# One stream of adjacency chunks over four buffers, a shorter ring of transposed tiles, own staging for the exchange

## What was changed

Both kinds of chunk go through one list and one ring of four buffers (nat). In range 0 chunks still alternate between two of them, since the other two stage the prologue. A chunk is loaded as soon as the last tile of the older chunk in its buffer is transposed. The exchange has two tiles of its own (rows_sb, res_sb), and the last layernorm uses m_sb and sq. The adjT ring has six buffers instead of eight, VectorE runs three tiles ahead instead of five, and hop-only tiles of a range are spread over steps 24 to 63 instead of 32 to 63.

```diff
@@ constants @@
-RING = 8
+RING = 6
 SPLIT = 2
 SQR = 4
-LEAD = 5
-HOP_START = 32
+LEAD = 3
+HOP_START = 24
 KEPT_BACK = 12
 SPLIT_V = (1, 3)
+NAT = 4
+EARLY = 2 * NC
@@ Plan @@
+    def add_chunk(self, block, col):
+        n = len(self.chunks)
+        buf = n % 2 if n < EARLY else n % NAT
+        older = [m for m, ch in enumerate(self.chunks) if ch.buf == buf]
+        if older:
+            assert self.tiles[self.chunks[older[-1]].last].v == V - 1
+            self.chunks[older[-1]].then = n
+        self.chunks.append(Chunk(block, col, buf, len(older), len(self.tiles)))
...
-            upto = len(units) * max(0, at + 1 - HOP_START) // (RANGE - HOP_START)
-            for b, c, w in units[placed:upto]:
-                self.hop(self.tile(b, c, w, True, step), step, 1 if rg + q // 2 >= NC else b % 2)
-            placed = upto
+            for n in range(placed, due[at]):
+                b, c, w = units[n]
+                ends = next(i for i in range(RANGE) if due[i] > n + V - 1 - w)
+                self.hop(self.tile(b, c, w, True, step), step, 1 if ends >= turned_over else b % 2)
+            placed = due[at]
@@ buffers @@
-        nat_g = [sb(f"nat_g{n}", [P, C, CW // A]) for n in range(2)]
-        nat_h = [sb(f"nat_h{n}", [P, C, CW // A]) for n in range(2)]
+        nat = [sb(f"nat{n}", [P, C, CW // A]) for n in range(NAT)]
...
+        rows_sb, res_sb = sb("rows_sb", [P, CW]), sb("res_sb", [P, CW])
...
-        def mid_tiles(c):
-            return in_g if c == NC - 1 else in_h
...
-        f_res, f_t, f_o = in_g[0:2], in_g[2:4], in_g[4:6]
+        f_res, f_t, f_o = ([t[:, :] for t in three] for three in (m_sb, sq[0:2], sq[2:4]))
@@ sync: load_cols @@
-                t = mid_tiles(c)
-                if c < NC - 1:
-                    sp.wait_ge(turned, max([v.n for v in tiles if v.hop_only and v.chunk == last_hop_chunk[c]], default=-1) + 1)
-                    sp.wait_ge(klo_rd, NC)
-                    sp.wait_ge(q_kept, DMA * 2 * (NC - 1))
+                if c == 0:
                     sp.wait_ge(xT_kept[0], DMA * NC // 2)
                     sp.wait_ge(xT_kept[1], DMA * NC // 2)
-                else:
-                    sp.wait_ge(turned, gates[-1].n + 1)
-                sp.dma_start(t[0], xT_dram[:, col_at(c)]).then_inc(cols_in, DMA)
+                sp.wait_ge(x1_kept, DMA * c)
+                sp.wait_ge(y_rd, 2 * c)
+                sp.dma_start(rows_sb[:, :], xT_dram[:, col_at(c)]).then_inc(cols_in, DMA)
@@ sync: loop @@
-                    if t.v == V - 1 and t.chunk + 2 < len(plan.chunks[t.hop_only]):
-                        if not t.hop_only or plan.chunk_range[t.chunk + 2] == plan.chunk_range[t.chunk]:
-                            sp.wait_ge(turned, t.n + 1)
-                            load_chunk(sp, t.hop_only, t.chunk + 2, (0, 1))
+                    if t.v == V - 1 and (n := plan.chunks[t.chunk].then) >= 0:
+                        sp.wait_ge(turned, t.n + 1)
+                        load_chunk(sp, n, (0, 1))
+                if step == RANGE - 1:
...
+                    load_chunk(sp, EARLY + 2, (0, 2, 1, 3))
+                    load_chunk(sp, EARLY + 3, (0, 2, 1, 3))
...
-                for n in range(2):
-                    if (c := at_mid(f"first{n}", step)) is not None and c < NC - 1:
-                        sp.wait_ge(x1_kept, DMA * (c + 1))
-                        sp.wait_ge(y_rd, 2 * (c + 1))
-                        load_chunk(sp, True, [i for i, r in enumerate(plan.chunk_range) if r == c + 1][n])
@@ scalar: next_chunk @@
-                n = t.chunk + 2
-                if t.v == V - 1 and n < len(plan.chunks[t.hop_only]):
-                    if not t.hop_only or plan.chunk_range[n] == plan.chunk_range[t.chunk]:
-                        act.wait_ge(turned, t.n + 1)
-                        load_chunk(act, t.hop_only, n, (2, 3))
+                n = plan.chunks[t.chunk].then
+                if t.v == V - 1 and n >= 0:
+                    act.wait_ge(turned, t.n + 1)
+                    load_chunk(act, n, (2, 3))
@@ vector: turn @@
-                nat, came = (nat_h, h_in) if t.hop_only else (nat_g, g_in)
+                ch = plan.chunks[t.chunk]
                 if t.v == 0:
-                    dve.wait_ge(came[t.chunk % 2], A * DMA * (t.chunk // 2 + 1))
+                    dve.wait_ge(nat_in[ch.buf], A * DMA * (ch.use + 1))
```

More of the change, by code:

```diff
@@ L25 @@
 DMA = 16
-RING = 8
+RING = 6
 SPLIT = 2
 SQR = 4
-LEAD = 5
-HOP_START = 32
+LEAD = 3
+HOP_START = 24
 KEPT_BACK = 12
 SPLIT_V = (1, 3)
+NAT = 4
+EARLY = 2 * NC
 MID = dict(evac0=-3, deg=0, evac1=1, deg_rd=1, cols=0, dinv=2, upd=3, relu=4, beta=4, rows=5, stat1=6, inv1=6,
            norm1a=8, norm1b=9, gamma=9, affine=10, stat2=12, inv2=12, norm2a=14, norm2b=15, ya=16, yb=17, x1=16,
-           yhi=18, ylo=18, keep=19, yt=20, yadd=21, first0=24, first1=28)
+           yhi=18, ylo=18, keep=19, yt=20, yadd=21)
 HALVES = (range(KT // 2), range(KT // 2, KT))
@@ L57 @@
 @dataclass
+class Chunk:
+    block: int
+    col: int
+    buf: int
+    use: int
+    first: int
+    last: int = -1
+    then: int = -1
+@dataclass
 class Visit:
@@ L71, in __init__ @@
         self.hops_of, self.tiles_of = [], []
-        self.chunks = ([], [])
-        self.chunk_range = []
+        self.chunks = []
         self.kept = []
@@ L86, in tile @@
     def tile(self, block, col, v, hop_only, step):
-        stream = self.chunks[hop_only]
         if v == 0:
[L89 to L92, removed]
+            self.add_chunk(block, col)
+        chunk = next(n for n in reversed(range(len(self.chunks))) if (self.chunks[n].block, self.chunks[n].col) == (block, col))
+        t = Tile(len(self.tiles), block, col, v, chunk, hop_only)
+        self.chunks[chunk].last = t.n
         self.tiles.append(t)
@@ L114, in add_range @@
         placed = 0
+        turned_over = V * 2 * (NC - rg)
+        due = [max(0, at + 1 - HOP_START) * len(units) // (RANGE - HOP_START) for at in range(RANGE)]
         for at in range(RANGE):
@@ L194, in build, with part @@
         mv = sb("mv", [P, KT, 2])
[L196 to L200, removed]
+        def part(whole, i):
+            return whole[:, 4 * i:4 * i + 4, :].rearrange("p a b -> p (a b)")
+        in_h = [part(nat[2 + n // 4], n % 4) for n in range(8)]
         p_x, p_xT, p_mT = in_h[0:2], in_h[2:4], in_h[4]
@@ L217, in build @@
             "const_in", "made", "vec_ps", "vec_done", "wt_ps", "wt_rd", "wg_ps", "wg_rd")
-        g_in, h_in = sems("g_in0", "g_in1"), sems("h_in0", "h_in1")
+        nat_in = sems(*(f"nat_in{n}" for n in range(NAT)))
         k_in, m_in, q_in = sems("k_in0", "k_in1"), sems("m_in0", "m_in1"), sems("q_in0", "q_in1")
@@ L265, in pairs, with load_chunk @@
             return t.rearrange("p (w t) -> p w t", w=2)
-        def load_chunk(eng, hop_only, n, parts=(0, 2, 1, 3)):
-            block_, col = plan.chunks[hop_only][n]
-            nat, came = (nat_h if hop_only else nat_g)[n % 2], (h_in if hop_only else g_in)[n % 2]
+        def load_chunk(eng, n, parts):
+            ch = plan.chunks[n]
             for a in parts:
-                src = adj[block_ * RB:(block_ + 1) * RB, col * CW + a * (CW // A):col * CW + (a + 1) * (CW // A)]
-                eng.dma_start(nat[a * BLK:(a + 1) * BLK, :, :],
-                              src.rearrange("(c s) w -> s c w", s=BLK)).then_inc(came, DMA)
+                src = adj[ch.block * RB:(ch.block + 1) * RB, ch.col * CW + a * (CW // A):ch.col * CW + (a + 1) * (CW // A)]
+                eng.dma_start(nat[ch.buf][a * BLK:(a + 1) * BLK, :, :],
+                              src.rearrange("(c s) w -> s c w", s=BLK)).then_inc(nat_in[ch.buf], DMA)
         def at_mid(name, step):
@@ L306, in last_use @@
             return max(t.hop for t in gates[rg * RANGE:(rg + 1) * RANGE] if t.col == c)
-        last_hop_chunk = [max(i for i, r in enumerate(plan.chunk_range) if r == rg) if rg in plan.chunk_range else -1
-                          for rg in range(NC)]
         @block.sync
@@ L339, in load_cols @@
             def load_cols(c):
-                t = mid_tiles(c)
-                if c < NC - 1:
-                    sp.wait_ge(turned, max([v.n for v in tiles if v.hop_only and v.chunk == last_hop_chunk[c]], default=-1) + 1)
-                    sp.wait_ge(klo_rd, NC)
-                    sp.wait_ge(q_kept, DMA * 2 * (NC - 1))
+                if c == 0:
                     sp.wait_ge(xT_kept[0], DMA * NC // 2)
                     sp.wait_ge(xT_kept[1], DMA * NC // 2)
-                else:
-                    sp.wait_ge(turned, gates[-1].n + 1)
-                sp.dma_start(t[0], xT_dram[:, col_at(c)]).then_inc(cols_in, DMA)
+                sp.wait_ge(x1_kept, DMA * c)
+                sp.wait_ge(y_rd, 2 * c)
+                sp.dma_start(rows_sb[:, :], xT_dram[:, col_at(c)]).then_inc(cols_in, DMA)
                 for a in range(A):
                     src = x[c * CW + a * (CW // A):c * CW + (a + 1) * (CW // A), :].rearrange("(k r) d -> r k d", r=BLK)
```

(44 more changed lines are left out.)

## What the kernel has to compute

```python
# x: (8192, 128) f32, adj: (8192, 8192) f32, sparse and symmetric in pattern, not in values
# layer 0: gated message passing
messages = x @ W_msg + b_msg
q, k = messages @ W_q, messages @ W_k
probs = sigmoid(q @ k.T / sqrt(128) + gate_bias)
aggregated = (probs * adj * adj) @ messages
u = relu(concatenate([x, aggregated], 1) @ W_upd + b_upd)
x1 = layernorm(x + (layernorm(u) * gamma + beta))
# layer 1: graph convolution with the same adj
a_hat = adj + eye(8192)
d = rsqrt(a_hat.sum(-1))
h = ((a_hat * d[:, None] * d[None, :]) @ x1) @ W + b
out = layernorm(x1 + relu(h))
```

## Where the time went without the edit

| | |
|---|---|
| median of three runs (lowest, highest) | 2912.93 us (2908.44, 2913.75) |
| the profiled execution | 2913.92 us, its span 2912.0 us |
| mean granted TensorE clock | 0.949 |
| TensorE matmuls busy | 2616.8 us (90%), 8326 matmuls |
| VectorE / ScalarE / GpSimd busy | 1714.6 (59%) / 1463.0 (50%) / 2092.8 us (72%) |
| DMA | 588.29 MB, mean 202 GB/s |

### Profiler output for the unedited kernel

The page is one execution under the profiler, slowest core; times in us unless marked ns, Lnnn a source line. Parts: engine busy times, 40 slices in busy tenths (PEclk is TensorE's granted clock), DMA queues, the critical chain, the costliest instruction groups (busy, mean ns, idle before and its releaser), DMA issues. The chain is left out here.

```text
span 2912.0 us, 26379 instructions
## 1 busy us (share of the span) xinstructions
PE 2616.8 (90%) x8326; PEld 1579.8 (54%) x8326; DVE 1714.6 (59%) x1873; ACT 1463.0 (50%) x1668; POOL 2092.8 (72%) x1817
## 2 busy tenths in 40 slices
PE   7889979998999899979998899989999989998664
PEld 4555545654665466546665565645555546654433
DVE  5555757665756665656666465655656545556553
ACT  4555655564556454644456444554444645533333
POOL 4666686786878677867878677787776877776554
PEclk9999989999999999989999999999999999999887
DMA  9888999889978997799989999798998786689993
GB/s 229 216 210 216 235 227 210 192 198 232 233 178 205 242 226 173 183 233 218 204 173 239 207 214 192 180 211 186 220 212 180 178 210 167 137 182 240 214 206 75
DMA packets 494688, 588.29 MB, mean 202 GB/s; under 512 B 18387, under 2 KB 453334, under 8 KB 494550
## 3 DMA queue, kind: packets, MB, share of 16 engines
q1 hardware_dynamic: 269974, 288.53, 45.6%
q10 hardware_dynamic: 224576, 298.09, 43.0%
HBM read 548.54 MB, written 38.01 MB: 201 GB/s over the span
## 5 line engine op out<-in xcount | busy, mean ns | idle before, releaser
L789 PE MATMUL lg<-q_sb,k_sb 128*128 128x512 f32 x3072 | 1011.7, 465 | 95.4 <-DVE sq L944 92.8
L944 DVE TENSOR_TENSOR sq<-lg,sq 128x1024 f32<-128x1024 f32 x512 | 622.2, 1215 | 791.8 <-ACT lg L618 791.3
L618 ACT ACTIVATE lg<-lg,gb_col 128x1024 f32<-128x1024 f32 x512 | 556.7, 1087 | 920.6 <-PE lg L789 895.8
L804 PE MATMUL acc<-sq,m_sb 128*128 128x512 f32 x2048 | 994.9, 609 | 0.0
L444 POOL TENSOR_TENSOR adj_lo<-adjT,adj_hi 128x1024 fp32r<-128x1024 f32 x256 | 605.7, 2376 | 388.4 <-ACT adj_hi L625 388.1
L789 PEld LDWEIGHTS lg<-q_sb,k_sb 128*128 128x128 f32 x3072 | 590.5, 193 | 450.2 <-issue 224.8
L937 DVE STREAM_TRANSPOSE adjT<-nat_g 128x1024 f32<-128x1024 f32 x512 | 627.2, 1229 | 211.1 <-DMA nat_g<-in_adj 203.2
L438 POOL TENSOR_TENSOR degp<-degp,adjT 128x512 f32<-128x512 f32 x496 | 636.1, 1283 | 96.2 <-DVE adjT L937 53.9
L440 POOL TENSOR_TENSOR degp<-degp,adjT 128x512 f32<-128x512 f32 x496 | 635.4, 1281 | 38.9
L804 PEld LDWEIGHTS acc<-sq,m_sb 128*128 128x128 f32 x2048 | 400.0, 197 | 366.8 <-issue 333.8
L614 ACT ACTIVATE sq<-adjT 128x1024 f32<-128x1024 f32 x512 | 538.2, 1051 | 18.7 <-issue 8.4
(11 more groups left out here) (98 smaller groups left out, 722.8 us busy)
## 6 DMA issues: line engine op xcount, KB each, us to landing
nat_g<-in_adj SPq DMA_DIRECT2D x260, 512.0 KB, 8.4
nat_g<-in_adj ACTq DMA_DIRECT2D x252, 512.0 KB, 6.8
nat_h<-in_adj SPq DMA_DIRECT2D x172, 512.0 KB, 9.9
nat_h<-in_adj ACTq DMA_DIRECT2D x116, 512.0 KB, 9.6
k_sb<-k_split ACTq DMA_DIRECT2D x56, 1024.0 KB, 10.2
m_sb<-messages ACTq DMA_DIRECT2D x56, 512.0 KB, 9.4
y_s<-y_split SPq DMA_DIRECT2D x21, 512.0 KB, 12.6
k_split<-k_sb SPq DMA_DIRECT2D x8, 1024.0 KB, 5.4
```

The source lines that it names most:

```text
L618: nc.scalar.activation(lg[g % 2][:, :], lg[g % 2][:, :], ACT.Sigmoid, bias=gb_col[:, :], scale=float(D) ** -0.5).then_inc(probs, 1)
L789: last = nc.tensor.matmul(lg[g % 2][:, bank(slot)], k_sb[j % 2][:, kp, tile_at(2 * t.v + slot)], q_sb[:, qp, bank(h)], start=(kp == 0 and ...
L804: last = nc.tensor.matmul(acc[:, bank(h)], m_sb[j % 2][:, tile_at(2 * t.v + slot)], sq[g % SQR][:, bank(slot)], start=(at in (0, V) and sl ...
L944: nc.vector.tensor_tensor(sq[g % SQR][:, :], lg[g % 2][:, :], sq[g % SQR][:, :], ALU.mult).then_inc(gated, 1)
```

## Measured

Run time went down by 2.4%.

The changed kernel takes 2841.62 us (median of four runs, 2838.96 to 2845.16), against 2910.68 us (four runs) for the kernel before, taken with it. The ratio is 0.9764, with a 95% interval of 0.9746 to 0.9783, so it is faster by about 69 us. The time lies in the range that was given, 18.6 us above the predicted 2823 us.

The account below looks back on a forecast made before the run. The prediction took TensorE to bound most of the span, with dips from lack of buffering. It summed 2913 - 100 (gate buffers) - 10 (tail) + 20 (ring and lead) = 2823 us, range 2750 to 2915 us.

Parts of the forecast that it names:

- TensorE sets the pace, and the dips come from late chunks: Most of the span: TensorE is the limit; 1200-1300 us loses about 28 us while VectorE waits 25.2 us for gate chunks.
- The dips are a lack of buffering, and two more gate buffers give 100 us: Ranges 1 to 7: four gate buffers, not two; waits cost about 225 us, 150 without range 0, 100 expected back.
- The ring of six and the lead of three cost 20 us: On GpSimd, which frees ring slots and makes the low parts: less slack left behind it, charged at 20 us.
- The earlier hop start only spreads the demand: Hop-only tiles: starting them earlier only spreads the demand; no term in the sum.
- The tail gives 10 us: Tail: 240 GB/s in 2600-2700 us is a full queue; two chunks more ahead save at most about 2 x 8.5 us, counted 10.

## Afterwards

### Why the total was close and the terms were not

The main cause of the measured gain is that the loads of the adjacency chunks are waited for less: VectorE's waits for them fell from 321.2 to 103.4 us. Its largest part comes from the shorter ring and lead, which were counted as a cost and alone make the kernel 54 us faster. Three parts of the change gain, and one takes part of it back. Built up from the kernel before, with ratios times 2911 us: the ring of six with a lead of three alone gives -54 us (2862.4 us measured); the exchange's staging apart, with the hop-only chunks refilled as soon as a buffer is free, gives -38 us more (2819.1 us, with two buffers for each kind of chunk and the hop from step 32); the hop start at 24 gives -25 us (2799.6 us); the one stream over four buffers gives +48 us (2841.6 us). Each step compares two ratios whose intervals are 0.2 to 0.3% wide on either side, so it is good to about 10 us, and each holds for this order of steps. They sum to -69 us.

**TensorE sets the pace, and the dips come from late chunks.** This held. In 1200-1300 us, in both kernels a stretch of range 4, it went from 231 to 302 matmuls. The sum of the waits does not rank kernels, though: the kernel before with only ScalarE's loads issued earlier has 161.9 us of them and takes 2799.8 us, with only the shorter ring and lead it has 114.3 us and takes 2862.4 us.

**The dips are a lack of buffering, and two more gate buffers give 100 us.** This step failed, though ranges 2 to 6 did become 101.7 us shorter. The gate chunks did not get four buffers to themselves; they share them with the hop-only chunks. With two buffers for gate chunks and two for hop-only ones, those ranges took 1572.8 us, against 1575.6 us in the changed kernel. The sum also put range 0 at a third of the 203.2 us of gate waits, where the trace has 49.3 us, a quarter. The two buffers of the kernel before were served late instead: ScalarE issued its two of a chunk's four loads a median 11.0 us after the buffer was free, where SyncE took 0.4 us. Moving only ScalarE's loads of chunks up to two steps earlier, in the kernel before, gave 2799.8 us, a gain of 111 us, more than the whole change. Whether four buffers would have hidden these late loads in the kernel before, with its ring of eight and lead of five, is not shown; no run has that. The Trainium skill, DMA: Bandwidth & Descriptors, section on the anatomy of one DMA, says that a DMA's semaphore wait happens on the sequencer that issues it, before dispatch. The trace agrees: two loads that wait for the same transposes were issued at 403.53 and 419.32 us by two engines.

**The ring of six and the lead of three cost 20 us.** This term had the wrong sign: they gave 54 us. In ranges 1 to 5 the gain is in steps 16 to 24: they took 167.7 us before, 126.3 us with ring and lead alone and 125.4 us in the changed kernel, and VectorE's waits for chunks in them fell from 50.5 to 0.4 us and none. How the lead does this is not shown. It is also the distance between the transpose that frees a buffer and ScalarE's squaring, behind which its loads stand, and a lead of three cut the delay from 11.0 to 3.1 us. But the same 3.1 us with a lead of five left these steps at 160.1 us and won in steps 24 to 40 instead. GpSimd did not become the limit. VectorE waited once for a ring slot that GpSimd held before, and the changed kernel lists no such wait:

```profile
DVE adjT L937 <- POOL degp L440: 7.3, 1, 7.3
```

Ring and lead do have a price, elsewhere: 8.7 us in range 0, and with them alone two waits of TensorE, 23.3 us together, for loads of y_s (the split y that the hop reads), which the changed kernel does not have.

**The earlier hop start only spreads the demand.** It was counted as nothing and is worth about 25 us, in ranges 5 and 6. That the exchange's own staging, with what follows from it for the loads of the hop-only chunks, was worth counting was missed too, about 38 us; the two waits for y_s, 23.3 us, went with it.

**The tail gives 10 us.** It gave 35.4 us. The reasoning was that 240 GB/s is a full queue; the changed kernel moved 274 GB/s in 2600-2700 us. Ring and lead alone give 23.6 us of it, and the four buffers 11.5 us over two.

**What was not seen.** The blocked buffers: in a fixed turn over four buffers, a hop-only chunk whose first and last tile are used 15 steps apart holds up the next gate chunk of its buffer. Four times VectorE stood idle for the load of a chunk that could be issued only when it was needed. Giving each chunk the buffer that is free first took 62 us off by the ratios (2787.5 us measured), and the four waits of 15.7 to 18.5 us were gone. And the 1 MB of the first exchange was queued behind 4 MB of chunks, for which TensorE waited 22.1 us; issuing it first gave 21 us by the ratios (2827.2 us measured).

So it was luck that the forecast of 2823 us came close to 2841.6 us: its errors offset each other. Ring and lead gave 74 us more than was counted (-54 instead of +20), and staging and hop start 63 us; the common stream, which was to bring 100 us and another 10 in the tail, took 48 us instead, 158 us to the other side. The three make -90 - 74 - 63 + 158 = -69 us.

The clock follows the dips. Its mean rose from 0.949 to 0.957, and TensorE's busy time for the same 8326 matmuls fell by 33.4 us. How much of the gain the clock gives is not shown: in the kernel before with ScalarE's loads earlier its mean was 0.968, and TensorE was busy for 2586.4 us, no less than in the changed kernel. The Trainium skill, TensorE: Matmul & The Clock Gate, section on the clock gate, calls the throttled state the default, which activity releases. The trace agrees: in 1300-1400 us, with TensorE busy for all 100 us, the granted clock is 1.00 of 2.4 GHz, and it fell from 1.00 in 320-340 us to a mean of 0.68, between 1.2 and 2.4 GHz, in the next 20 us, in which TensorE worked 1.66 us.

Left open: how the 54 us split between ring and lead, why steps 16 to 24 of a range lose less with the short one, and what four buffers give with a lead of five. None of these was tried, nor was the changed kernel with ScalarE's loads earlier.

### What to carry to other kernels

Where a buffer is refilled by several engines, compare the time at which each of them issues its part with the time at which the buffer came free; a load placed behind work that runs some steps later gives away part of what double buffering is for (here a median 11.0 of some 23 us between the buffer's last read and the next chunk's first). Before adding buffers or merging streams, move the issue. When streams of different pace share a ring, choose the buffer that is free first, or count for each chunk how many steps lie between the last use of its buffer and its own first use: a minimum of one step was a stall of 15.7 to 18.5 us here, in a ring of four.

### What the runs showed of the hardware

A busy share of the DMA engines near one does not show that they can move no more. The kernel before moved 240 GB/s in 2600-2700 us at a share of 1.03, and the changed kernel 274 GB/s at 0.98; over the same part of the tail, 63 to 163 us from its start, the kernel before moved 245 GB/s at 1.04. Within the kernel before the two do not go together either: 214 GB/s at a share of 1.09 in 1300-1400 us, and 221 GB/s at 0.95 in the 100 us before.

The engine that issues a load also sets when it starts: of one chunk's loads, whose buffer was free from 403.5 us on, SyncE issued its two at 403.53 us and ScalarE its two at 419.32 us.
